# Mixture of experts, then causal attention with a null key, on one core: null value folded out of the values, and another order and routing form in the experts' stage

## The chip, the cores and the metric

The program runs on one core of a Trainium2 chip, as one launch. The metric is device time in microseconds. Before the change three runs gave 339.82 us at the median, from 338.15 to 340.21.

## The reference, cut to what matters

The input is 16 sequences of 128 tokens with 128 features. First a mixture of experts is added to it (8 experts of width 64, the two best per token, and one shared expert of width 128), then a causal attention with 16 heads of 64, one shared key and value head, and one null key in front of the keys.

```python
logits = (x @ wt.T + g @ wg.T) / 2            # one row of g per sequence
scores = softmax(logits); w, idx = top_k(scores, 2); w = w / w.sum()
y = sum over the two: w * ((leaky(x @ w_gate) * (x @ w_up)) @ w_down)
x = x + y + leaky(x @ sw_gate) * (x @ sw_up) @ sw_down

xn = ln(x); q = l2norm(xn @ Wq) * q_scale; k, v = split(xn @ Wkv)
k = l2norm([null_k, k]) * k_scale; v = [null_v, v]
sim = 8 * q @ k.T + [null_bias, rel_pos_bias]   # causal, masked
out = softmax(sim) @ v
x = x + ln(out @ Wout)
```

Since the weights of a softmax sum to one, `softmax(sim) @ v` is also `null_v + P @ (v - null_v)`, where `P` are the weights without the null key's. The relative bias comes from a small network on positions.

## The kernel before, in words

Each engine has its own list of instructions in an order written out by hand; semaphores tie them together. `PE` is TensorE, `ACT` ScalarE, `DVE` VectorE, `POOL` GpSimd, `SP` the queue that issues every DMA. The features are fp32.

**Experts' stage.** The 16 sequences form four groups of 512 tokens. A group has five chunks, four with two experts each and one with the shared expert, so there are 20 chunks. `gate_up(n)` (lines 373 and 376) makes both projections of chunk n, ScalarE applies the leaky function (754), VectorE multiplies (`gated`, 1178), GpSimd multiplies an expert's chunk by the tokens' coefficients (`weighted`, 1674), and `down(n)` (391) adds the chunk to the group's sum in PSUM. The routing makes the coefficients in two rounds: the first for group 0, the second for groups 1 to 3. In each, the logits are made with experts on partitions (346), a group's term is added (1112), they are transposed (355), `route` finds the two best in three parts (1151 to 1171), and the coefficients are transposed (361), copied (748), stored to a DRAM scratch (254) and loaded back (266), spread over 64 partitions per expert, with eight DMAs per group. All of these stand in SP's queue in order, also the weights and the tokens at the start. `hidden_T` and the network on positions lie between the chunks.

**Attention stage.** It goes batch by batch, and `step(n)` on each engine interleaves the norms and queries of batch n, the scores and exponentials of batch n-1 and the outputs of batch n-2. `scores(m, half)` writes eight heads to two PSUM banks `SB` (486); `biased_scores` (1303) adds the bias, writes the sum to SBUF and each head's smallest value to `mx`; `maxima` (1314) takes the smaller of that and the null key's logit; ScalarE makes exponentials and their sums (824); VectorE adds and inverts the sums (1323, 1332); GpSimd scales the weights (1740); TensorE transposes them (500), VectorE copies them (1340), `values` (518) multiplies by the values, ScalarE copies the outputs (871). The weights of the null key go their own way: `null_weights` on GpSimd (1730), a transposition (564), a copy (880), and a last product of the projection (579, after 578) with `nvw`, which is made once by `null_value` (585).

What a wait means for the score banks is in these lines:

```python
if half == 1:
    pe.wait_ge(e_s[0], m + 1)
    pe.wait_ge(e_s[1], m + 1)
```

## Time and profile before

| | |
|---|---|
| median of three runs | 339.82 us |
| profiled execution | 339.69 us |
| its span | 337.9 us |
| TensorE busy, mean granted clock | 293.0 us, 0.954 |
| VectorE busy | 248.6 us |
| ScalarE busy | 212.8 us |
| GpSimd busy | 143.0 us |

The span runs from the first to the last instruction. A granted clock of 1 is TensorE's full 2.4 GHz, 0.5 the lower level of 1.2 GHz. A busy time counts an instruction from its begin to its end, also where the engine is held up inside it. The experts' stage takes the first 86 us, the start of the attention the next 68, its regular turns 151, and the last two batches 33.

### The profile page before, as it was taken

What the parts mean: (1) busy time and instruction counts of PE and PEld (TensorE: products, weight loads), DVE (VectorE), ACT (ScalarE), POOL (GpSimd) and SP (SyncE); (2) the same over time, 40 slices, a digit from 0 to 9 for tenths busy, and PEclk for the clock granted to TensorE, in tenths of its full rate; (3) what the DMA queues carried; (4) which work ended last, traced back from release to release, by engine and by line L of the source; (5) the groups of instructions that cost most, each with busy time, mean ns of one, the idle gap of its engine ahead of it and who ended that gap; (6) DMA issues with size and microseconds to landing.
All of it is one profiled execution on the core that took longest, in us unless ns stands there. A gap on an engine that the chain in (4) does not pass through costs nothing.

```text
span 337.9 us, 7389 instructions
## 1 busy us (share of the span) xinstructions
PE 293.0 (87%) x1963; PEld 193.3 (57%) x1963; DVE 248.6 (74%) x1155; ACT 212.8 (63%) x839; POOL 143.0 (42%) x271
## 2 busy tenths in 40 slices
PE   3996938999895979799999999999999999999862
PEld 1433615666553656567567576675775756757642
DVE  1483623769766596878989989889898898998720
ACT  2240211222468397878888988888889888897821
POOL 2105007566202224454463644535636446355532
PEclk9997985999997699999999999999999999999987
DMA  4527057131000000000000000000000000000000
GB/s 125 156 81 233 6 137 190 46 76 53 0 3 0 0 4 1 0 19 3 9 2 9 11 0 11 10 3 8 3 11 8 4 8 3 10 0 11 10 8 8
DMA packets 21614, 10.79 MB, mean 32 GB/s; under 512 B 4139, under 2 KB 21315, under 8 KB 21573
## 3 DMA queue, kind: packets, MB, share of 16 engines
q1 hardware_dynamic: 21572, 10.32, 11.3%
q8 instruction: 16, 0.26, 0.3%
q14 instruction: 26, 0.20, 0.2%
HBM read 9.19 MB, written 1.13 MB: 31 GB/s over the span
## 4 chain that ended last, share of the span: by engine, by line
PE 53%; ACT 17%; DVE 13%; issue 7%; DMA 4%; SPq 3%; POOL 2%; POOLq 0%; ACTq 0%; DVEq 0%
ACT pr L824 11%; PE bk L578 10%; PE bk L500 6%; PE bk L486 6%; PE bq L549 5%; PE bq L391 4%; PE bk L373 4%; PE bk L376 3%; DVE nm L1314 3%; PE bk L518 3%; ACT q L854 3%; ACT oT L871 3%; SPq L266 3%; DVE ssb L1303 3%; PE bq L530 2%
## 5 line engine op out<-in xcount | busy, mean ns | idle before, releaser
L824 ACT ACTIVATE pr<-ssb,nm 128x128 f32<-128x128 f32 x256 | 98.9, 388 | 7.8 <-DVE nm L1314 7.7
L1740 POOL TENSOR_TENSOR pr<-pr,rden 128x512 f32<-128x512 f32 x64 | 66.5, 1039 | 66.3 <-DVE rden L1332 66.3
L1303 DVE CUSTOM_DVE_ANT_0 ssb<-bk,bias 128x128 f32<-128x128 f32 x256 | 58.5, 285 | 13.2 <-PE bk L486 13.1
L1340 DVE COPY pT<-bk 128x512 f32<-128x512 f32 x64 | 43.7, 682 | 6.2 <-PE bk L500 6.1
L824 ACT ACTIVATION_READ_ACCUMULATOR pr<-ssb,nm 128x1 f32 x256 | 48.1, 188 | 0.0
L500 PE MATMUL bk<-const,pr 128*128 128x128 f32 x256 | 41.7, 287 | 5.6 <-POOL pr L1740 3.8
L500 PEld LDWEIGHTS bk<-const,pr 128*128 128x128 f32 x256 | 28.6, 144 | 23.6 <-POOL pr L1740 15.1
L518 PE MATMUL bk<-pT,kvs 128*64 128x256 f32 x256 | 35.6, 399 | 2.6 <-issue 1.7
L1674 POOL TENSOR_TENSOR hh<-hh,cb 128x512 f32<-128x512 f32 x16 | 19.9, 1265 | 41.9 <-DMA cb<-coef_scratch 36.8
L486 PE MATMUL bk<-kT,qT 64*128 64x128 f32 x512 | 37.4, 286 | 0.0
L578 PE MATMUL bk<-wo,oT 128*128 128x128 f32 x256 | 33.9, 288 | 2.2 <-ACT anT L880 1.1
L486 PEld LDWEIGHTS bk<-kT,qT 64*128 64x128 f32 x512 | 31.3, 188 | 7.5 <-issue 7.5
L578 PEld LDWEIGHTS bk<-wo,oT 128*128 128x128 f32 x256 | 31.3, 200 | 5.5 <-issue 5.5
L530 PE MATMUL bq<-wq,xT 128*128 128x512 f32 x64 | 30.9, 600 | 1.4 <-DVE xa L1187 1.4
L754 ACT ACTIVATE gs<-bk 128x512 f32<-128x512 f32 x20 | 11.9, 595 | 32.0 <-PE bk L373 32.0
L391 PEld LDWEIGHTS bq<-wd,hh 128*128 128x128 f32 x160 | 21.1, 200 | 17.4 <-POOL hh L1674 10.5
L391 PE MATMUL bq<-wd,hh 128*128 128x128 f32 x160 | 22.0, 287 | 9.9 <-POOL hh L1674 9.9
L1719 POOL TENSOR_TENSOR pnd<-nm,nnl 128x8 f32<-128x8 f32 x32 | 6.5, 202 | 47.3 <-issue 27.5
L916 ACT ACTIVATE qT<-bq 128x512 f32<-128x512 f32 x32 | 18.8, 588 | 12.1 <-PE bq L549 12.1
L373 PE MATMUL bk<-xT,wg 128*128 128x512 f32 x40 | 23.7, 679 | 0.0
L518 PEld LDWEIGHTS bk<-pT,kvs 128*64 128x64 f32 x256 | 16.2, 138 | 11.6 <-issue 4.0
L376 PE MATMUL bk<-xT,wu 128*128 128x512 f32 x40 | 22.6, 648 | 0.2 <-DVE hh L1178 0.2
(178 smaller groups left out, 494.6 us busy)
## 6 DMA issues: line engine op xcount, KB each, us to landing
cb<-coef_scratch SPq DMA_DIRECT2D x32, 128.0 KB, 3.6
xa<-in_x SPq DMA_DIRECT2D x4, 256.0 KB, 3.2
biasr<-relbias_scratch SPq DMA_DIRECT2D x4, 256.0 KB, 4.2
out<-ores SPq DMA_DIRECT2D x16, 64.0 KB, 1.6
wq<-in_L_cond_Wq SPq DMA_DIRECT2D x1, 512.0 KB, 4.7
wo<-in_L_cond_Wout SPq DMA_DIRECT2D x1, 512.0 KB, 5.7
rows<-in_p_rows SPq DMA_DIRECT2D x1, 304.0 KB, 4.6
wg<-in_L_cond_w_gate SPq DMA_DIRECT2D x4, 64.0 KB, 2.6
```

The costliest lines, as they stand in the source:

```text
L373: mm(GATE[n % 2][:], wg[:, c, :], x_q, start=True, stop=True).then_inc(m_gate, 1)
L376: mm(UP[n % 2][:], wu[:, c, :], x_q, start=True, stop=True).then_inc(m_up, 1)
L391: last = mm(Y[q % 2][:, i * H:(i + 1) * H], hh[:, n % SLOTS, i * T:(i + 1) * T], wd[:, c, :], start=False, stop=(c == MC - 1), skip_group_ ...
L486: last = mm(SB[r][:, i * T:(i + 1) * T], qT[rows_r, m % 2, HG * half + i, :], kT[rows_r, m % 2, :], start=False, stop=True, skip_group_che ...
L500: last = tr(PTB[:, i * T:(i + 1) * T], pr[:, g, i, :], ident)
L518: last = mm(XB[D * r:D * r + D, w:w + 256], kvs[:, m % 2, NH + D:], pT[:, 2 * half + r, w:w + 256], start=True, stop=True)
L530: mm(bq[:, half, :], xT[:, m * T:(m + 1) * T], wq[:, half * 512:(half + 1) * 512], start=True, stop=True).then_inc(t_q[half], 1)
L578: mm(PB[:, 0:H], oT[:, m % 2, c, :], wo[:, c, :], start=(c == 0), stop=False)
L824: last = fn(pr[:, g, i, :], ssb[:, g, i, :], ACT.Exp, scale=-1.0, bias=nm[:, m % 2, h:h + 1], accum_out=rsum[:, m % 2, h:h + 1])
L1303: last = v.tensor_tensor_reduce(ssb[:, g, i, :], SB[g % 2][:, i * T:(i + 1) * T], bias[:, h, :], 1.0, 3e38, ALU.add, ALU.min, mx[:, h:h + 1])
L1340: v.tensor_copy(pT[:, g, :], PTB[:]).then_inc(c_pT[g], 1)
L1740: g_.tensor_tensor(pr[:, g], pr[:, g], by_head, ALU.mult).then_inc(e_pn[g], 1)
```

## The change

It has two parts.

The first is the null value. The null key's value is subtracted from every value (`value_differences`, GpSimd, 128x64 per batch; `values` waits for it), and is added again as a bias of the copy of the outputs. The null key's weights are then needed in the sums alone: their product on GpSimd, the transposition, the copy, the ninth product of the projection and the preparation of `nvw` go away. `biased_scores` writes a head's smallest value to the first column of that head's scores in PSUM instead of `mx`, `maxima` reads it there, and so `scores` waits for the maxima (`e_nm`) where it waited for the bias adds (`e_s`). The order of the steps on all engines is another.

The second is the experts' stage. The weights of gate and up come by six DMAs of ScalarE's queue, ahead of its table load; the tokens come first in SP's queue. The first round's logits are made with tokens on partitions, the group's term by a product with the broadcast condition, so that no bias add and no transposition is left in that round; the experts are ordered by their place in the chunk. The coefficients lie in DRAM so that a load reads long runs: 2 KB per chunk, two or four chunks at once, with two DMAs for a group (four for the first group, in halves). The loads of the third and fourth group wait for a whole group's products. The order of tokens, chunks and the second round is another.

```diff
+            load_tokens(0)
             load(const[:, C_FIRST], a["c_const"][:, C_FIRST], l_route)
             load(router[:], a["p_router"], l_route)
             load(cond[:], a["cond_64"], l_route)
-            load_tokens(0)
-            load_gate_up(0)
-            load_gate_up(1)
+            for g in range(1, NG):
+                load_tokens(g)
             for r in range(2):
                 load(masku[D * r:D * r + 1], a["mask"].rearrange("(o b) t -> o b t", o=1), l_mask)
-            load_tokens(1)
...
-            def load_coefficients(q):
...
+            def load_coefficients(q, half=None):
+                if q >= 2:
+                    sp.wait_ge(m_h, EC * (q - 1))
+                lo, hi = (0, EC) if half is None else (EC // 2 * half, EC // 2 * half + EC // 2)
+                for e in range(2):
+                    src = bass.AP(tensor=coefs.tensor, offset=((2 * q + e) * EC + lo) * GT,
+                                  ap=[[0, M], [1, (hi - lo) * GT]])
+                    sp.dma_start(cb[M * e:M * e + M, q % 2, lo:hi, :].rearrange("p c t -> p (c t)"),
+                                 src).then_inc(l_cbh if half == 0 else l_cb[q], 16)
             store_coefficients(0)
-            load_coefficients(0)
...
+            def group_logits():
+                pe.wait_ge(one["v_wt"], 4)
+                mm(LG[:, 0:32 * GB], zrow[:, 0:128], zrow[:, 0:32 * GB], start=True, stop=False, skip_group_check=True)
+                for i in range(GB):
+                    mm(LG[:, 32 * i:32 * i + E], condB[:, i, :], wgT[:, 0, 0:E], start=False, stop=False,
+                       skip_group_check=True)
+                mm(LT[:, 64:64 + B], wgT[:].rearrange("p g e -> p (g e)"), condT[:], start=True,
+                   stop=True).then_inc(one["p_gl"], 1)
             def logits(r):
                 if r == 0:
+                    pe.wait_ge(one["a_xT"], 1)
+                    for i in range(GB):
+                        last = mm(LG[:, 32 * i:32 * i + E], xT[:, i * T:(i + 1) * T], wtT[:, 0:E], start=False, stop=True,
+                                  skip_group_check=True)
+                    last.then_inc(one["p_lgT"], 1)
+                if r == 1:
                     pe.wait_ge(one["v_gl"], 1)
-                else:
...
-            pe.wait_ge(one["v_wt"], 3)
-            mm(LT[:, 64:64 + B], wgT[:].rearrange("p g e -> p (g e)"), condT[:], start=True,
-               stop=True).then_inc(one["p_gl"], 1)
+            group_logits()
             logits(0)
             gate_up(0)
-            logits_T(0)
+            tokens_T(1)
+            tokens_T(2)
+            coefficients_T(0)
+            tokens_T(3)
             gate_up(1)
-            tokens_T(1)
+            logits(1)
             gate_up(2)
-            coefficients_T(0)
-            tokens_T(2)
+            logits_T()
             gate_up(3)
-            tokens_T(3)
             gate_up(4)
-            logits(1)
+            down(0)
             gate_up(5)
-            down(0)
-            logits_T(1)
+            down(1)
             gate_up(6)
-            down(1)
+            coefficients_T(1)
+            down(2)
             gate_up(7)
-            down(2)
+            down(3)
             gate_up(8)
-            down(3)
-            coefficients_T(1)
-            gate_up(9)
             down(4)
             hidden_T(1)
-            gate_up(10)
-            down(5)
+            gate_up(9)
             pe.wait_ge(one["v_hT"], 1)
             pe.wait_ge(l_pos, L_POS)
             mm(LT[:, 0:H], phT[:], w1[:], start=True, stop=True).then_inc(one["p_h1"], 1)
+            gate_up(10)
+            down(5)
             gate_up(11)
             down(6)
+            down(7)
             gate_up(12)
-            down(7)
             down(8)
             hidden_T(2)
...
                 pe.wait_ge(c_kT, m + 1)
                 pe.wait_ge(c_qT[half], m + 1)
                 if half == 1:
-                    pe.wait_ge(e_s[0], m + 1)
-                    pe.wait_ge(e_s[1], m + 1)
+                    pe.wait_ge(e_nm[0], m + 1)
+                    pe.wait_ge(e_nm[1], m + 1)
                 elif later(m):
-                    pe.wait_ge(e_s[2], m)
-                    pe.wait_ge(e_s[3], m)
+                    pe.wait_ge(e_nm[2], m)
+                    pe.wait_ge(e_nm[3], m)
                 else:
...
                     return
+                pe.wait_ge(g_vs, m + 1)
                 pe.wait_ge(c_pT[2 * half], m + 1)
                 pe.wait_ge(c_pT[2 * half + 1], m + 1)
                 if half == 1:
                     pe.wait_ge(c_oT[0], m + 1)
                 elif later(m):
...
                 if later(m):
                     pe.wait_ge(c_out, m)
                 else:
                     pe.wait_ge(one["a_xnT"], NG)
-                    pe.wait_ge(one["v_nvw"], 1)
...
+                    last = mm(PB[:, 0:H], oT[:, m % 2, c, :], wo[:, c, :], start=(c == 0), stop=(c == PAIRS - 1))
+                last.then_inc(t_out, 1)
             def step(n):
+                queries(n, 0)
+                values(n - 2, 0)
                 queries(n, 1)
-                queries(n, 0)
                 probs_T(n - 2, 3)
                 scores(n - 1, 1)
                 values(n - 2, 1)
                 keys_values(n)
-                null_weights_T(n - 2)
                 probs_T(n - 1, 0)
                 project(n - 2)
                 queries_T(n, 0)
                 queries_T(n, 1)
                 probs_T(n - 1, 1)
                 scores(n, 0)
-                values(n - 1, 0)
                 probs_T(n - 1, 2)
...
             fn = nc.scalar.activation
+            def load(dst, src, s):
+                act.dma_start(dst, src).then_inc(s, 16)
+            weights = ((wg, "L0_cond_w_gate", "L0_cond_sw_gate"), (wu, "L0_cond_w_up", "L0_cond_sw_up"))
+            for part, (lo, hi) in enumerate(((0, 1), (1, EC))):
+                for dst, experts, _ in weights:
+                    load(dst[:, lo:hi, :].rearrange("p c (e m) -> p (c e) m", m=M),
+                         a[experts][2 * lo:2 * hi].rearrange("e h m -> h e m"), l_w[part])
+            for dst, _, shared in weights:
+                load(dst[:, EC, :], a[shared], l_w[2])
             nc.scalar.preload_act_table_set("natural_log_exp_and_others")
             def rsqrt_seed(dst, tmp, src, s, base):
...
+                   ACT.Identity, bias=nvcol[:, 0:1]).then_inc(c_oT[half], 1)
             def norm_seeds(m):
                 if not live(m):
             def step(n):
                 output(n - 3)
+                queries_T(n - 1, 1)
+                squared_queries(n, 0)
                 exps(n - 1, 0)
+                null_probs(n - 1, 0)
                 squared_queries(n, 1)
-                null_probs(n - 1, 0)
+                outputs_T(n - 2, 0)
                 exps(n - 1, 1)
-                squared_queries(n, 0)
+                keys_values(n)
                 outputs_T(n - 2, 1)
-                keys_values(n)
-                null_weights_T(n - 2)
                 norm_seeds(n)
                 exps(n - 1, 2)
                 unit_keys(n)
+                null_probs(n - 1, 1)
                 queries_T(n, 0)
                 keys_T(n)
-                null_probs(n - 1, 1)
                 output_seed(n - 2)
                 exps(n - 1, 3)
-                queries_T(n, 1)
-                outputs_T(n - 1, 0)
...
+            def by_place(ap):
+                return ap.rearrange("p (c e) -> p e c", e=2)
+            v.tensor_copy(wtT[:, 0:E].rearrange("p (e c) -> p e c", e=2), by_place(bk[0][:, 0:E])).then_inc(one["v_wt"], 1)
+            for g in range(NG):
+                last = v.tensor_copy(wgT[:, g, 0:E].rearrange("p (e c) -> p e c", e=2), by_place(bk[0][0:D, E:2 * E]))
+            last.then_inc(one["v_wt"], 1)
+            link(v.tensor_copy(ranks8[:].rearrange("p (e c) -> p e c", e=2), by_place(const[:, C_RANK:C_RANK + E])))
+            cond_all = bk[0][0:D, 2 * E:2 * E + B]
+            v.tensor_copy(condB[:], cond_all[:, 0:GB].rearrange("p (i o) -> p i o", o=1).to_broadcast(
+                [D, GB, T])).then_inc(one["v_wt"], 1)
+            v.tensor_copy(condT[:], cond_all).then_inc(one["v_wt"], 1)
+            def group_logits():
+                dve.wait_ge(one["p_gl"], 1)
+                for k, g in enumerate(ROUND[1]):
...
-                    v.tensor_tensor(coef, picked, by_batch(inverse), ALU.mult).then_inc(one["v_cf"], 1)
+                    k = len(ROUND[r])
+                    v.tensor_tensor(rt[:, 7, 0:n].rearrange("p b e -> p (b e)").rearrange(
+                                        "p (k e i) -> p i k e", k=k, e=E),
+                                    picked.rearrange("p (i k) e -> p i k e", k=k),
+                                    inverse.rearrange("p (i k o) -> p i k o", k=k, o=1).to_broadcast([128, GB, k, E]),
+                                    ALU.mult).then_inc(one["v_cf"], 1)
             def gated(n):
                 dve.wait_ge(m_up, n + 1)
...
                     last = v.tensor_tensor_reduce(ssb[:, g, i, :], SB[g % 2][:, i * T:(i + 1) * T],
-                                                  bias[:, h, :], 1.0, 3e38, ALU.add, ALU.min, mx[:, h:h + 1])
+                                                  bias[:, h, :], 1.0, 3e38, ALU.add, ALU.min, SB[g % 2][:, i * T:i * T + 1])
                 last.then_inc(e_s[g], 1)
             def maxima(m, g):
                 hs = slice(HG * g, HG * g + HG)
                 dve.wait_ge(e_s[g], m + 1)
                 dve.wait_ge(e_nl, 2 * m + 2)
-                v.tensor_tensor(nm[:, m % 2, hs], mx[:, hs], nnl[:, m % 2, hs], ALU.min).then_inc(e_nm[g], 1)
+                v.tensor_tensor(nm[:, m % 2, hs], SB[g % 2][:].rearrange("p (i t) -> p t i", t=T)[:, 0], nnl[:, m % 2, hs], ALU.min).then_inc(e_nm[g], 1)
             def sums(m, g):
...
             def step(n):
+                sums(n - 2, 3)
+                biased_null_logits(n - 1)
+                inverse_sums(n - 2, 3)
                 maxima(n - 1, 0)
                 probs_T(n - 2, 2)
                 biased_scores(n - 1, 1)
                 maxima(n - 1, 1)
+                query_norms(n, 0)
                 probs_T(n - 2, 3)
                 sums(n - 1, 0)
                 query_norms(n, 1)
                 inverse_sums(n - 1, 0)
+                biased_scores(n - 1, 3)
                 biased_scores(n - 1, 2)
                 sums(n - 1, 1)
-                query_norms(n, 0)
+                key_norm(n)
                 maxima(n - 1, 2)
-                key_norm(n)
                 scaled_norms(n)
-                biased_scores(n - 1, 3)
+                probs_T(n - 1, 0)
+                inverse_sums(n - 1, 1)
                 inverse_norms(n, 1)
                 inverse_norms(n, 2)
-                inverse_sums(n - 1, 1)
                 inverse_norms(n, 3)
+                maxima(n - 1, 3)
                 unit_queries(n, 0)
                 unit_queries(n, 1)
-                probs_T(n - 1, 0)
-                maxima(n - 1, 3)
                 output_sums(n - 2)
+                sums(n - 1, 2)
                 output_variance(n - 2)
-                null_logits(n)
-                sums(n - 1, 2)
                 inverse_sums(n - 1, 2)
                 probs_T(n - 1, 1)
+                null_logits(n)
                 biased_scores(n, 0)
-                sums(n - 1, 3)
-                inverse_sums(n - 1, 3)
-                biased_null_logits(n)
...
                 q, c = divmod(n, MC)
                 pool.wait_ge(m_hu, n + 1)
-                pool.wait_ge(l_cb[q], 32 * EC)
+                if q == 0 and c < EC // 2:
+                    pool.wait_ge(l_cbh, 32)
+                else:
+                    pool.wait_ge(l_cb[q], 32)
...
-                by_group = "p (G r i) -> p G r i"
-                g_.tensor_tensor(an[:].rearrange("p (G i r) -> p G r i", G=2, r=2),
-                                 pn[:, m % 2].rearrange(by_group, G=2, r=2),
-                                 rden[:, m % 2].rearrange(by_group, G=2, r=2), ALU.mult).then_inc(g_an, 1)
+            def value_differences(m):
+                if not live(m):
+                    return
+                pool.wait_ge(c_kv, m + 1)
+                vd = kvs[:, m % 2, NH + D:]
+                g_.tensor_tensor(vd, vd, nvrow[:], ALU.subtract).then_inc(g_vs, 1)
             def normalised_probs(m, g):
...
             def step(n):
+                value_differences(n - 2)
+                output(n - 3)
                 normalised_probs(n - 2, 3)
-                output(n - 3)
                 null_shifts(n - 1, 0)
-                null_weights(n - 2)
                 normalised_probs(n - 1, 0)
+                null_shifts(n - 1, 1)
                 normalised_probs(n - 1, 1)
-                null_shifts(n - 1, 1)
                 output_variance(n - 2)
```

## Rows read from the trace of the kernel before

**Rows 1.** Stretches: us, busy us (count) of PE, PEld, DVE, ACT, POOL, clock, DMA, GB/s.

```profile
25.30:29.59 4.29, 1.01 (x4) 0.10 (x2) 0.69 (x1) 0.46 (x1) 1.32 (x2) 1.00 0.59 174
29.59:45.50 15.91, 15.89 (x67) 9.79 (x67) 9.71 (x34) 3.72 (x9) 3.61 (x3) 0.89 0.33 93
45.50:52.07 6.57, 0.00 (x1) 0.01 (x1) 0.39 (x1) 0.00 (x0) 1.32 (x2) 0.65 0.72 179
52.07:58.00 5.93, 5.93 (x17) 3.90 (x18) 2.68 (x8) 0.41 (x2) 4.80 (x4) 0.53 0.78 200
...
86.02:153.97 67.95, 57.38 (x390) 37.32 (x388) 50.32 (x253) 48.07 (x185) 21.50 (x41) 0.92 0.01 3
153.97:304.92 150.95, 143.64 (x1122) 98.65 (x1123) 135.29 (x694) 128.63 (x540) 74.98 (x165) 1.00 0.02 6
304.92:337.90 32.98, 21.75 (x161) 16.18 (x161) 15.37 (x80) 16.83 (x72) 14.53 (x36) 0.89 0.03 9
```

**Rows 2.** Chain of waits, experts' stage: start us, us, what.

```profile
1.94 2.90 DMA xa<-in_x
...
13.42 0.20 DVE rs L1151
...
18.62 1.39 DMA coef_scratch<-cT
...
20.03 0.68 SPq L266
...
24.71 3.39 DMA cb<-coef_scratch
...
38.00 0.86 PE bk L373 x2
...
39.72 0.89 PE bq L391 x8
...
41.06 1.53 DMA coef_scratch<-cT
...
47.20 3.41 DMA cb<-coef_scratch
...
50.75 1.27 POOL hh L1674
```

**Rows 3.** Chain of waits, one turn of the attention loop.

```profile
221.81 0.27 PE bk L564
...
222.63 2.02 PE bk L578 x16
224.65 0.41 PE bk L579 x2
...
226.99 1.10 PE bk L486 x15
```

**Rows 4.** VectorE groups, 153.97 to 304.92: count, busy us, mean ns, idle before.

```profile
L1303 DVE CUSTOM_DVE_ANT_0 ssb<-bk,bias 128x128 f32<-128x128 f32 x177 | 40.5, 284 | 4.6 <-PE bk L486 4.6
...
L1314 DVE TENSOR_TENSOR nm<-mx,nnl 128x4 f32<-128x4 f32 x44 | 15.8, 360 | 1.5
...
L1303 DVE DVE_READ_ACCUMULATOR2_ANT mx<- 128x1 f32 x176 | 14.3, 81 | 0.0
L1390 DVE TENSOR_TENSOR qh<-bq,nw 128x512 f32<-128x512 f32 x22 | 14.2, 686 | 0.6 <-DVE nw L1380 0.3
```

**Rows 5.** Timeline of the same turn: start us, us, engine, line, operation.

```profile
229.54 1.04 POOL L1740 TENSOR_TENSOR pr<-pr,rden 128x512 f32<-128x512 f32 x1
229.62 0.98 DVE L1314 TENSOR_TENSOR nm<-mx,nnl 128x4 f32<-128x4 f32 x1
```

**Rows 6.** Timeline, VectorE, first round of the routing.

```profile
13.64 0.19 DVE L1152 TENSOR_TENSOR rt<-bk,rs 128x32 f32<-128x32 f32 x1
...
13.98 0.18 DVE L1154 TENSOR_TENSOR rt<-rt,const 128x32 f32<-128x32 f32 x1
```

**Rows 7.** Costliest groups of the page, ScalarE.

```profile
L824 ACT ACTIVATION_READ_ACCUMULATOR pr<-ssb,nm 128x1 f32 x256 | 48.1, 188 | 0.0
```

487 lines of the change are left out of this document (205 added, 282 removed).

## The prediction

> **What bounds the kernel now.** I read the stretches of the span first, then the chain of waits in the experts' stage, then one turn of the attention loop in the chain, and last the costs of the operations that the change touches. The reader should see three different limits.
>
> In the experts' stage the limit is a transfer. TensorE works 1.01 of the 4.29 us from 25.30, does nothing at all in the 6.57 us from 45.50, and after each gap runs at a lowered mean granted clock, 0.89 in the 15.91 us from 29.59 and 0.53 in the 5.93 us from 52.07 [rows 1]. The chain says what it waits for: coefficients go to DRAM (1.39 us), eight loads are issued one after the other at 0.65 us each (the row of 0.68 is the first; 20.03 to 24.71), the last lands 3.39 us later; the second round does the same from 41.06, and the product with the coefficients starts at 50.75 [rows 2]. Undisturbed, a chunk costs 0.86 + 0.86 + 0.89 = 2.61 us of TensorE [rows 2].
>
> In the attention stage eleven turns fill 150.95 us, 13.72 each, with TensorE busy for 143.64 and VectorE for 135.29 [rows 1]. No engine is full; the turn is a loop through three of them: projection, query and key transposes, scores, bias and maximum on VectorE, exponentials on ScalarE, outputs, null weights, projection. The maximum of 4 columns should take 0.15 us; its mean is 360 ns [rows 4], since one in four takes 0.98: it starts at 229.62 and ends at 230.60, where GpSimd's 1.04 us product of 229.54 ends (230.58) [rows 5]. Both its inputs lie in SBUF.
>
> The profiled execution took 339.69 us (span 337.9), 0.13 under the median 339.82. The sum is made against 339.7.
>
> **Experts' stage.** First round. The tokens are loaded first instead of fourth, about 1.2 us earlier than the issue at 1.94 [rows 2], of which the router's constants, now behind them, take back 0.4. Six weight loads leave SP's queue for ScalarE's; ScalarE pays about 0.5 us for each (a 0.65 us load issue is the nearest row) before its table load, so some 5 us, and its first copy comes at about 5, so this is free; if it isn't, it is 1 us. Logits by token take away a bias add of 512 columns (0.69 as for the same shape in [rows 4]), a transposition, and a wait on the group copies, and add some 18 narrow TensorE passes and a broadcast copy of 512 columns on VectorE. I bound the start of the routing at 1 to 5 us before 13.42 [rows 2] and take 3.5. The first gated product (0.69) no longer stands inside the routing, so the store comes 4.2 earlier, at 14.4 instead of 18.62. Then 1.39 for the store, two issues instead of eight for the first half (1.3), 3.39 to land and 1.27 for the product [rows 2]: 21.8. TensorE stood still from about 26.3 (25.30 + 1.01 [rows 1]); with one gate-up (1.72) fewer ahead of the first down projection it comes there at about 24.5. The stall of 3.3 us is gone.
>
> Second round. The transposition of its coefficients now stands behind chunk 6 instead of 8, 2 x 2.61 = 5.2 earlier, and the first stall (3.3) and its slow clock (15.91 x 0.11 = 1.75) are gone ahead of it: the store moves from 41.06 to about 30.8. Store 1.53, two issues 1.3, landing 3.41 to 5.6 (1 MB at the 188 GB/s or so that the slow stretches show, 179 and 200 [rows 1]), product 1.27: 38.3 to 40.5. TensorE wants it at 45.5 - 3.3 - 1.75 = 40.4. So that stall goes too, but with no margin to spare.
>
> Gone in all: 3.3 + 1.75 + 6.57 + 5.93 x 0.47 = 14.4. One thing is put in: the position network's product now follows gate-up 9 directly and waits for the gated product and a copy, about 1.1 us. **Term: -13.3**, taken as -13.5 with the two transposes saved. Ends: -8, if the second load still stalls and the clock falls with it, and -17, if the earlier start comes on top. The waits for whole groups (four products instead of one) on the third and fourth load cost nothing while the loads are 10 us ahead of their products. Bias tables, loaded after these, are not waited for now and move earlier with the rest.
>
> **Attention turn.** Three things leave the old loop: the maximum's stall, (360 - 150) x 44 / 11 = 0.84 us per turn [rows 4], since one input is now PSUM; the null weights' transposition and copy, from 221.81 to the projection at 222.63, 0.82; and their product, 0.41 [rows 3]. GpSimd's null weights give way to a difference of 64 columns, off the path. Adding the null value's column in the output copy costs nothing over a copy. One copy of 144 columns (0.28) moves ahead of the second output copy. That loop would be 13.72 - 0.84 - 0.82 - 0.41 + 0.28 = 11.9.
>
> It won't be the longest any more. VectorE is busy 135.29 / 11 = 12.30 per turn, 11.46 without the stall. In the new order the next turn's first score has to follow the first half of the unit queries; behind that only the second half (0.69), one copy of transposed probabilities of the same 512 columns (the same) [rows 4] and five small operations of 0.17, 2.2 together, lie outside the loop. So VectorE gives 9.25; from there to the end of the scores is the stretch that ran from 225.06 (224.65 + 0.41) to 228.09 (226.99 + 1.10), 3.03 [rows 3]; hops between engines some 0.4. That makes 12.7. TensorE alone needs 143.64 / 11 - 0.41 - 0.27 = 12.4. I take 12.75. **Term: 11 x 0.97 = -10.7.** Ends: 12.3 (-15.6) and 13.4 (-3.5), the latter if scores, which now wait for the maxima and not only for the bias adds, and the two-input sums that now fall under GpSimd's output product, give back 0.3 each.
>
> The maximum's new input has a price of its own. Routing does the same operation with PSUM and with SBUF as first input: 0.19 and 0.18 [rows 6], so 0.01 x 64 = 0.6 us at most; I leave it in the rounding. The Trainium skill, page "VectorE: DVE Perf Modes", section on the TRN2 errata, speaks against the change: it puts a fixed 120 cycles on a PSUM input and 58 on an SBUF one. At its 0.96 GHz that is an estimated 65 ns, 4.1 us over 64 maxima, and the sum by it would be 315.
>
> **Ends of attention.** From 86.02 to 153.97 [rows 1] three batches start up; they lose the null value's product and the same stalls in part, in a new order: -2, ends +3 and -5. After 304.92 the last two batches go through null weights with nothing beside them, 0.82 + 0.41 each [rows 3]: -2.4, ends 0 and -3.5.
>
> **Sum:** 339.7 - 13.5 - 10.7 - 2 - 2.4 = 311.1.
>
> **Rivals.**
> The turn does not shorten. For it: the holding of the score banks until the maxima, and locks that only change their victim (sums and null logits have two SBUF inputs too). Against: 0.41 + 0.82 are work removed. Time: 339.7 - 13.5 - 2.4 = 324. Chance 0.15.
> The coefficients still come late. For it: 64 rows of 8 KB are few for one load, and no row shows such a load; the second round has no margin. Against: 512-byte pieces of the same total landed in 3.4. Half of 14.4 stays: 318. Chance 0.12.
> Slower: VectorE has to write each maximum to PSUM. No row shows VectorE writing there. Now its read-out (81 ns) hides under the next head's add [rows 4]; ScalarE's comparable read-out takes 188 [rows 7]. If the write no longer overlaps, I price it at a small operation's 0.16: 256 heads x 0.16 = +41, and 352. It decides from (28.6 + 3.4) / 256 = 0.125 us per head. Even at the 0.107 that lies between 188 and 81 the kernel would be at 338. Against: the next head's add, which hides the read-out, is 284 ns long [rows 4], so a write may double and still be covered. Chance 0.04.
> The gains cancel against new waits in attention's start and the experts' stage, 337 to 343: 0.03.
>
> **Numbers.** Forecast 0.66: 311, its own range 302 to 318. The 8-in-10 range takes in the two rivals of the same sign at its top and the ends of the terms below: 301 to 324. About 1% (3.4 us) is what can be told from no change. Faster 0.92, the same 0.03, slower 0.05.
>
> **What would show it.** After: no TensorE gap before the first down projection and at most 2 us before the sixth; SP's issues of coefficients 10 instead of 32; stage ends at about 72; maxima of 0.15 to 0.2 us without exception; projections 12.75 apart; read-out rows near 81 ns, still under the next head's add. I am wrong in the turn if projections stay 13.4 or more apart, in the first stage if the product with the sixth chunk's coefficients waits beyond 42, and in sign if the starts of two heads' adds lie 0.125 us further apart than before.

## The result and the profile after the change

The changed kernel takes 320.77 us (median of 4 runs, 317.46 to 321.31), the kernel before, measured beside it, 339.31. The ratio is 0.9435, 95% interval 0.9364 to 0.9506. The time lies in the range of 301 to 324 and 9.8 us above the predicted 311. The profiled execution took 320.68 (span 318.9). One execution among all those behind the times below, 323.48 us with the plain output copy, was slow and is left out of that run's time.

Stretches of the changed kernel, cut at the first down projection, the first queries, the third projection and the fourteenth; columns as in [rows 1].

```profile
0.00:27.01 27.01, 20.60 (x70) 11.86 (x70) 13.21 (x46) 7.21 (x13) 6.81 (x9) 1.00 0.61 152
27.01:78.23 51.22, 48.49 (x240) 30.95 (x239) 42.01 (x96) 12.97 (x33) 25.56 (x21) 1.00 0.43 101
78.23:144.27 66.04, 54.97 (x361) 35.81 (x361) 49.34 (x252) 46.97 (x179) 21.00 (x40) 0.90 0.01 3
144.27:288.74 144.47, 137.24 (x1090) 95.00 (x1090) 127.95 (x694) 129.61 (x528) 75.58 (x166) 1.00 0.02 7
288.74:318.90 30.16, 18.49 (x153) 13.64 (x153) 15.29 (x73) 17.29 (x70) 14.40 (x35) 0.96 0.03 8
```

In the kernel before the first queries start at 88.68, the third projection at 153.97. So the four terms of the sum came out like this (spans):

| Term | before | after | change | predicted | miss |
|---|---|---|---|---|---|
| experts' stage, to the first queries | 88.68 | 78.23 | -10.45 | -13.5 | +3.05 |
| start of attention, to the third projection | 65.29 | 66.04 | +0.75 | -2 | +2.75 |
| eleven turns | 150.95 | 144.47 | -6.48 | -10.7 | +4.22 |
| last batches | 32.98 | 30.16 | -2.82 | -2.4 | -0.42 |
| sum | 337.9 | 318.9 | -19.0 | -28.6 | +9.6 |

**The gaps of the experts' stage are gone**, as forecast. The timeline shows the second round's transposition, store, loads and product, and the down projection that uses it (start, us, engine, line, operation):

```profile
33.54 0.33 SPq L237 DMA_DIRECT2D coef_scratch<-cT  x1
35.07 2.37 SPq L248 DMA_DIRECT2D cb<-coef_scratch  x4
...
42.12 0.30 PEld L427 LDWEIGHTS bk<-w,phT 128*128 128x128 f32 x2 [1.81 <-DVE phT L1230]
42.13 0.49 PE L427 MATMUL bk<-w,phT 128*128 128x128 f32 x2 [0.98 <-DVE phT L1230]
42.44 3.72 POOL L1653 TENSOR_TENSOR hh<-hh,cb 128x512 f32<-128x512 f32 x3 [13.29 <-DMA cb<-coef_scratch]
44.58 0.97 PEld L386 LDWEIGHTS bq<-wd,hh 128*128 128x128 f32 x8 [0.23 <-issue]
44.58 1.16 PE L386 MATMUL bq<-wd,hh 128*128 128x128 f32 x8
```

GpSimd's product starts at 42.44 and its first piece is done before TensorE comes for it at 44.58; before, TensorE stood still up to the product at 50.75 [rows 1, 2]. The granted clock is 1.00 throughout, where [rows 1] had 0.89 and 0.53. Ten load issues take the place of 32. The one new wait, 0.98 us for the position network, was priced at 1.1.

**VectorE in the attention loop**, the groups that answer to [rows 4] (count, busy us, mean ns, idle before), 144.27 to 288.9:

```profile
L1284 DVE CUSTOM_DVE_ANT_0 ssb<-bk,bias 128x128 f32<-128x128 f32 x176 | 44.7, 314 | 6.9 <-PE bk L480 6.9
...
L1284 DVE DVE_READ_ACCUMULATOR2_ANT bk<- 128x1 f32 x176 | 24.7, 140 | 0.0
...
L1295 DVE TENSOR_TENSOR nm<-bk,nnl 128x4 f32<-128x4 f32 x44 | 7.0, 158 | 0.6
L1393 DVE TENSOR_TENSOR nnl<-nnt,rows 128x8 f32<-128x8 f32 x22 | 5.0, 270 | 0.0
```

The maxima take 158 ns instead of 360, none of the 64 more than 203. But the add is 314 ns instead of 284 and the read-out, which now goes to PSUM, 140 instead of 81.

### The profile page after: what moved, and what is told of

It is laid out like the page before. It is cut to its first block, busy times and chain, and to the rows that moved or that the text cites. A ratio compares the mean times of both kernels' runs of the same rounds, so it can differ in the third digit from the quotient of the medians.

```text
span 318.9 us, 7195 instructions
## 1 busy us (share of the span) xinstructions
PE 279.8 (88%) x1910; PEld 187.3 (59%) x1910; DVE 247.8 (78%) x1157; ACT 214.1 (67%) x823; POOL 143.4 (45%) x270
## 4 chain that ended last, share of the span: by engine, by line
PE 67%; DVE 17%; issue 9%; ACT 2%; POOL 1%; DMA 1%; SPq 0%; POOLq 0%; DVEq 0%; ACTq 0%
PE bk L480 10%; PE bk L494 8%; PE bk L513 8%; PE bq L525 8%; PE bk L564 8%; PE bq L544 6%; PE bq L386 4%; PE bk L368 4%; PE bk L371 4%; DVE ssb L1284 3%; PE bk L475 3%; DVE bk L1284 2%; PE bk L536 2%; DVE pT L1321 1%; DMA cond<-in_cond 1%
## 5 line engine op out<-in xcount | busy, mean ns | idle before, releaser
L1284 DVE CUSTOM_DVE_ANT_0 ssb<-bk,bias 128x128 f32<-128x128 f32 x256 | 65.2, 314 | 13.9 <-PE bk L480 13.6
L1321 DVE COPY pT<-bk 128x512 f32<-128x512 f32 x64 | 44.1, 689 | 12.7 <-PE bk L494 12.4
L494 PEld LDWEIGHTS bk<-const,pr 128*128 128x128 f32 x256 | 30.0, 146 | 18.1 <-POOL pr L1711 15.0
L564 PE MATMUL bk<-wo,oT 128*128 128x128 f32 x256 | 32.4, 280 | 8.8 <-issue 8.8
L564 PEld LDWEIGHTS bk<-wo,oT 128*128 128x128 f32 x256 | 29.8, 191 | 12.6 <-issue 12.6
L1284 DVE DVE_READ_ACCUMULATOR2_ANT bk<- 128x1 f32 x256 | 35.9, 140 | 0.0
L525 PE MATMUL bq<-wq,xT 128*128 128x512 f32 x64 | 34.6, 631 | 1.4 <-DVE xa L1168 1.4
L852 ACT ACTIVATE oT<-bk,nvcol 128x512 f32<-128x512 f32 x32 | 21.8, 681 | 4.7 <-PE bk L513 4.7
L835 ACT ACTIVATE q<-bq 128x512 f32<-128x512 f32 x32 | 18.9, 589 | 8.5 <-PE bq L525 8.4
L544 PE MATMUL bq<-const,qh 128*128 128x128 f32 x128 | 22.0, 305 | 2.4 <-DVE qh L1371 2.0
L1328 DVE TENSOR_REDUCE ss<-q 128x8 f32<-128x512 f32 x32 | 21.6, 679 | 2.9 <-ACT q L835 2.9
```

The source lines that it names most:

```text
L494: last = tr(PTB[:, i * T:(i + 1) * T], pr[:, g, i, :], ident)
L525: mm(bq[:, half, :], xT[:, m * T:(m + 1) * T], wq[:, half * 512:(half + 1) * 512], start=True, stop=True).then_inc(t_q[half], 1)
L544: last = tr(bq[:, half, c * T:(c + 1) * T], qh[:, 2 * cc:2 * cc + 2, :].rearrange("p h d -> p (h d)"), ident)
L564: last = mm(PB[:, 0:H], oT[:, m % 2, c, :], wo[:, c, :], start=(c == 0), stop=(c == PAIRS - 1))
L852: fn(oT[:, m % 2, 4 * half:4 * half + 4, :].rearrange("p c t -> p (c t)"), XB[:], ACT.Identity, bias=nvcol[:, 0:1]).then_inc(c_oT[half], 1)
L1284: last = v.tensor_tensor_reduce(ssb[:, g, i, :], SB[g % 2][:, i * T:(i + 1) * T], bias[:, h, :], 1.0, 3e38, ALU.add, ALU.min, SB[g % 2][:, ...
```

## The experiments

All are edits of the changed kernel or of one another; ratios are to the kernel before, measured beside each. Two numbers are read from each trace besides the time: the distance of the projections (the turn) and the stretch from the first queries to the third projection (the start).

**The front: router constants first.**

```
+ load(const first part); load(router); load(cond)
  load_tokens(0)
- load(const first part); load(router); load(cond)
```

> The changed kernel with one edit: the router's constants, the router and the condition are issued ahead of the first tokens, as they were before. In the changed kernel TensorE's first transposition starts at 5.43 instead of 3.20, waiting for the condition (issued at 2.17, landed 3.2 us later), and from 27 us on TensorE has no stall longer than 1.4 us, so a later start should pass one to one to the stage's end (first queries at 78.23). Theory S (the order on SP's queue and the tokens in front of the condition make the late start): the first transposition comes at 3.3 to 3.9, the first queries at 76.2 to 76.8, the time is 1.5 to 2.1 us under the changed kernel's 320.7 (318.6 to 319.2). Rival W (it is the second queue, ScalarE's weights, that slows every early transfer): the first transposition stays behind 4.6, and the time is within 0.7 of 320.7. Rival B (the start is covered: the stage is set by the coefficients after all): the transposition is early, but the first queries stay at 78.0 to 78.4.

Measured: 318.44 us, ratio 0.9365 (0.9339 to 0.939). The condition arrives earlier, but then the tokens are missing:

```profile
3.99 0.27 PE L308 MATMUL bk<-const,router 8*128 8x8 f32 x1 [3.99 <-DMA cond<-in_cond]
...
6.16 1.11 PE L317 MATMUL bq<-const,xa 128*128 128x128 f32 x4 [1.78 <-DMA xa<-in_x]
```

The first down projection stays at 27.08, the first queries at 78.39: theory S misses for the stage. The 2.3 us came from elsewhere: the start of attention took 63.42 instead of 66.04, with not one instruction of it changed. What differs there is TensorE's clock. The changed kernel, 114 to 122 and 130 to 138, and then this run, same stretches (the number after the counts in brackets is the granted clock):

```profile
114.00:122.00 8.00, 7.34 (x44) 4.81 (x43) 4.43 (x17) 4.93 (x17) 2.48 (x7) 0.79 0.01 3
130.00:138.00 8.00, 6.58 (x41) 4.57 (x42) 3.94 (x23) 4.44 (x17) 3.47 (x10) 0.79 0.03 8
```

```profile
114.00:122.00 8.00, 7.20 (x49) 4.28 (x50) 5.63 (x25) 5.55 (x18) 3.62 (x9) 1.00 0.01 3
130.00:138.00 8.00, 6.97 (x51) 4.21 (x51) 5.46 (x28) 5.45 (x22) 4.33 (x12) 1.00 0.03 9
```

In its trace the changed kernel falls to the lower level (1.2 GHz) three times in the start, once near 95 as this run does and twice more. Its four executions fit that: three with a mean granted clock of 0.975 or 0.976 took 320.68 to 321.31, the one with 0.986, the mean of this run too, took 317.46. So some 3 us of the median hang on two drops that three of its executions seem to have and one not.

**The accumulator back in SBUF**, without and with the maxima read from there.

```
- ..., ALU.add, ALU.min, SB[g % 2][:, i * T:i * T + 1])
+ ..., ALU.add, ALU.min, mx[:, h:h + 1])
  second run, also: v.tensor_tensor(nm..., mx[:, hs], nnl..., ALU.min)
```

> The changed kernel, but each head's accumulator is written to SBUF instead of PSUM, while the operation that takes the maxima still reads a PSUM column with the null logits, with the same waits (so it no longer takes the true maximum: that part is left out). In the changed kernel the heads' adds start 0.2475 us apart (314 ns, read-out 140), before 0.212 (284, 81). Theory P (the write to PSUM costs 0.035 us a head, and the eight heads between the two halves of scores lie on the loop): heads 0.21 apart, the projections 12.80 to 12.95 apart instead of 13.15, the start of attention (first queries to the third projection, 66.0) 0.5 to 1.7 shorter, the time 2.5 to 5 under 320.7. Rival O (TensorE's own order fills the stretch between the two halves of scores, 3.8 us of work there, so VectorE's price is covered): heads 0.21 apart, projections 13.10 to 13.15, the time within 1 of 320.7.

> The same as the run before it, but the maxima are taken from the SBUF accumulators, as before the change (the computation is whole again): both inputs of that operation lie in SBUF. The difference to the run before it is the hold alone, in which VectorE's two-SBUF-input operations end with GpSimd's. The prediction put that hold at 0.84 us a turn. Theory H (it is on the path): one maximum in four takes 0.6 to 1 us, and the projections lie 0.4 to 0.9 further apart than in the run before it; against the changed kernel -0.1 to +0.6 a turn, so the time 320 to 327. Rival N (in the new order the maxima rarely meet a GpSimd product, or their stalls fall into VectorE's idle time): projections within 0.1 of the run before it.

Measured: 313.85 (0.9222, 0.9195 to 0.9249) and 312.77 (0.9207, 0.917 to 0.9244). The heads, first in the changed kernel, then in the first of the two:

```profile
202.27 0.32 DVE L1284 CUSTOM_DVE_ANT_0 ssb<-bk,bias 128x128 f32<-128x128 f32 x1
202.52 0.14 DVE L1284 DVE_READ_ACCUMULATOR2_ANT bk<- 128x1 f32 x1
202.52 0.32 DVE L1284 CUSTOM_DVE_ANT_0 ssb<-bk,bias 128x128 f32<-128x128 f32 x1
```

```profile
197.41 0.29 DVE L1285 CUSTOM_DVE_ANT_0 ssb<-bk,bias 128x128 f32<-128x128 f32 x1
197.62 0.08 DVE L1285 DVE_READ_ACCUMULATOR2_ANT mx<- 128x1 f32 x1
197.62 0.29 DVE L1285 CUSTOM_DVE_ANT_0 ssb<-bk,bias 128x128 f32<-128x128 f32 x1
```

Starts are 0.25 apart with the write to PSUM and 0.21 without. The turn falls from 13.13 to 12.83 in both, 3.4 us in eleven; the start falls to 62.5 and 61.7, with one clock drop instead of three. Theory P holds for the turn; the time fell more than it allowed, by the drops. Beside the run with the constants first, which has one drop too, the start is 1.0 shorter (62.46 for 63.42) and the time 4.6, both within what theory P allowed. The hold by GpSimd, theory H, misses: with two SBUF inputs the maxima take 186 ns in the mean, and the turn is the same to 0.01.

```profile
L1296 DVE TENSOR_TENSOR nm<-mx,nnl 128x4 f32<-128x4 f32 x43 | 8.0, 186 | 0.6
```

**A plain output copy.**

```
- ACT.Identity, bias=nvcol[:, 0:1])
+ ACT.Copy)
```

> The changed kernel with the copy of the outputs as a plain copy, without the null value's column (that addition is left out). In the changed kernel this copy takes 681 ns, before 589, and its second one ends the 0.55 us in which TensorE waits for each projection. Theory C (0.09 us a copy on the path): copies of 0.59, the wait ahead of the projection 0.46, projections 13.05 apart, the last batches 0.2 to 0.4 shorter, the time 1.0 to 2.2 under 320.7. Rival N (another wait takes its place at once): projections 13.15, the time within 0.5 of 320.7.

Measured: 318.36 (0.9386, 0.9328 to 0.9445), copies of 590 ns, the turn 13.15: theory C misses. The two executions with a mean clock of 0.984 took 317.78 and 318.36, the one with 0.975 took 321.55, no less than the changed kernel at 0.986 and 0.975. The chain of waits tells why. In the changed kernel it names TensorE alone in such a turn; here, with the copy 0.09 shorter, it runs through VectorE's heads and small operations, at the same pace (from 201.9 to 209.8):

```profile
by line: issue 29.2%; DVE ssb L1284 28.8%; DVE bk L1284 16.5%; DVE ss L1328 9.4%; DVE nnl L1393 4.8%; DVE den L1304 3.2%; DVE nm L1295 2.2%; DVE rden L1313 2.1%; PE bk L480 1.5%; DVE pT L1321 1.3%; DVE k L1336 1.1%; DVEq L1294 0.3%; DVEq L1
```

TensorE's wait ahead of the projection falls from 0.55 to 0.37 us, and behind the projection a new wait for VectorE's unit queries comes in:

```profile
196.63 2.02 PE L564 MATMUL bk<-wo,oT 128*128 128x128 f32 x16 [0.37 <-issue]
198.86 0.66 PE L544 MATMUL bq<-const,qh 128*128 128x128 f32 x4 [0.21 <-DVE qh L1371]
```

Less time for each head shortened the turn, less time for the copy did not. So in the changed kernel the longest loop goes through VectorE, by little: with the shorter heads of the SBUF runs TensorE's own order is the limit, 12.27 us busy and 0.56 idle in a turn of 12.83.

**Earlier release of the score banks**, on the second SBUF run.

```
- pe.wait_ge(e_nm[0], m + 1); pe.wait_ge(e_nm[1], m + 1)
+ pe.wait_ge(e_s[0], m + 1);  pe.wait_ge(e_s[1], m + 1)
  (and the same for e_nm[2], e_nm[3])
```

> Built on the run with the maxima in SBUF (projections 12.82 apart, 312.8 us): the scores wait again for the bias adds alone, as before the change, instead of for the maxima, so each pair of score banks comes free about 0.2 us earlier. Theory R (the late release, which the prediction priced at 0.3 us a turn in its upper end, is on the path): projections 12.5 to 12.7, the time 309 to 311.5. Rival N (in that run TensorE's operation ahead of the second half of scores, the transposition of the last probabilities at 212.06, waits for GpSimd's product that ends at 212.01, after the banks are nearly free): projections 12.80 to 12.85, the time within 1 of 312.8.

Measured: 313.65 (0.9261, 0.9223 to 0.9298), turn 12.83. Rival N: holding the banks until the maxima costs nothing.

**Mask products ahead of the projection**, on the run before.

```
  probs_T(n - 1, 0)
+ score_masks(n, 0)
  project(n - 2)
  ...
- scores(n, 0)
+ scores(n, 0, masks=False)
```

> The run m3_early_banks, and in the attention loop TensorE does the two mask products of the next scores (0.43 us) ahead of the projection instead of behind the transposes, in the 0.55 us in which it waits there for the output copy. Theory O (TensorE's own work in its order plus this one wait makes the turn: 12.49 busy and 0.55 to 0.65 idle in the changed kernel): the work leaves the path behind the projection and the turn shortens by 0.3 to 0.45, to 12.4 to 12.5, the time 308 to 309.5. Rival V (the loop through VectorE's key and query norms ends later than TensorE: the query transposes would wait for the unit queries instead): projections 12.75 to 12.85, a new wait in front of the query transposes.

Measured: 311.64 (0.9191, 0.9158 to 0.9224), turn 12.67, between the two. The wait ahead of the projection shrank to 0.17, and GpSimd's queue became the limit:

```profile
209.67 0.19 POOL L1739 TENSOR_TENSOR onw<-onw 128x1 f32<-128x1 f32 x1
209.97 0.29 POOL L1741 TENSOR_SCALAR nmr<-omv,onw 128x1 f32<-128x1 f32 x1
210.22 0.32 POOL L1709 TENSOR_TENSOR kvs<-kvs,nvrow 128x64 f32<-128x64 f32 x1
```

The difference ends at 210.54; TensorE's values product starts at 210.59.

**The weights behind the table load, and the whole front.**

```
  f2: + preload_act_table_set(...) ahead of ScalarE's six weight loads
  f1: the same, the router constants first, and
- tokens_T(0); group_logits()
+ group_logits(); tokens_T(0)
```

> The changed kernel with one edit: ScalarE loads its function table first and issues the six weight loads behind it, 1.3 us later. Putting the constants first moved the condition's landing from 5.4 to 4.0 but the tokens' from before 5.8 to 6.2, and the first queries stayed at 78.4. Theory W (the weights on the second queue slow the first loads): the first transposition at 4.2 to 4.9, the transposes of the tokens end 0.5 to 1 earlier, the first queries at 77.2 to 77.8. Rival S (order on SP's queue alone): first transposition 5.2 to 5.5, first queries 77.9 to 78.5. The total can move by another 1.2 us for each clock drop that the start of attention loses or gains, so the verdict is read from the stage.

> The changed kernel with three edits of its front: the router's constants and condition ahead of the tokens, the weights' issues behind the table load, and the group logits (2.45 us of TensorE) ahead of the first tokens' transposes, in the time in which TensorE waits for them. Theory E (the stage is TensorE's own work from its first operation on, so that an earlier start passes to its end): the logits end 1.5 to 2.5 earlier than in the changed kernel (there 11.65), the first queries at 76.0 to 77.0, 1.2 to 2.2 earlier. Rival B (the stage's end is set by the coefficients' way through DRAM or by the second half's loads): logits early, first queries at 77.8 to 78.4, and a stall of TensorE ahead of a down projection.

Measured: 319.65 (0.9431, 0.9388 to 0.9473) and 320.97 (0.945, 0.94 to 0.95). First transposition at 5.95 and 4.01, first down projection at 26.86 and 27.35, first queries at 78.11 and 78.78. Theory W misses, and so does E. In the second run TensorE starts 1.4 us earlier and is no further at the first gate-up: it waits 1.49 for VectorE's copies and 0.69 for ScalarE's, and its first products run at half their later pace (as they do in both kernels).

```profile
4.01 0.27 PE L308 MATMUL bk<-const,router 8*128 8x8 f32 x1 [4.01 <-DMA cond<-in_cond]
...
5.89 0.28 PE L323 MATMUL bk<-zrow 1*128 1x128 bf16 x1 [1.49 <-DVE condT L1074]
6.10 1.87 PE L325 MATMUL bk<-wgT,condB 64*128 64x8 f32 x8
...
10.15 1.87 PE L335 MATMUL bk<-wtT,xT 128*128 128x8 f32 x8 [0.69 <-ACT xT L718]
11.88 2.05 PE L368 MATMUL bk<-xT,wg 128*128 128x512 f32 x2
```

The first gate product takes 2.05 here and 1.02 later, twice the time, though the profile's clock column reads 1.00; why stays open. Rival B is right about the time, but not for the reason it gave: no down projection waits. TensorE waits earlier, 0.43 us at 17.58, for the routing's result.

**Without the eight narrow passes.**

```
- for i in range(GB):
-     mm(LG[:, 32 * i:32 * i + E], condB[:, i, :], wgT[:, 0, 0:E], ...)
```

> The changed kernel without the eight narrow TensorE passes that put the group's share into the first logits (that share is left out). The prediction named them and gave them no price in the stage's end. In the changed kernel they take 1.87 us from 7.54, from 27 us on TensorE has next to no stall in the stage, and the way from the first down projection (27.01) to the first queries (78.23) was 51.2 to 51.6 us in each of the runs of the front. Theory T (TensorE's work is the stage, so passes cost what they take): first down at 25.2 to 25.7, first queries at 76.3 to 76.9. Rival B (the first coefficients' way, or the half rate at which the first matrix products run until some 15 us, takes the gain back): first down at 26.5 to 27.2 and first queries at 77.7 to 78.4. The total also moves by about 1.2 us with each clock drop in the start of attention, so the stage decides.

Measured: first down projection at 26.00, first queries at 77.38, 1.0 and 0.85 earlier: between the theories, about half of the 1.87 us. The other half went into a longer wait for the routing, 1.32 us (shown further down). The time, 321.51 (0.949, 0.9465 to 0.9515), does not show the gain: all four executions had a low mean clock (0.970 to 0.975), and the traced one the three drops.

**TensorE kept busy in the start**, on the run with the masks.

```
+ fill(5)          # 128x512 products into the projection's idle bank
  probs_T(0, 0)
+ fill(3)
  queries_T(1, 0)
```

> The run w1_masks_early with eight products that nobody reads (128x512 floats into the projection's bank, 0.43 us each), five ahead of the first transposition of probabilities, where TensorE stands still for 2.72 us (92.3 to 95.0), and three ahead of the second batch's query transposes, where it stands for 1.52 us. In that run the granted clock is at half from about 95 to 102 behind these gaps, and TensorE's operations there take twice their time. Theory C (the drop follows from the gaps and costs time): the clock stays at 1.00 there, first queries to third projection 59.5 to 61.5 instead of 62.5, the time 1 to 3 us under 311.6, mean granted clock of the run 0.99 or more. Rival N (the drop comes anyway, or VectorE sets the pace there): 62.3 to 62.8, the time within 0.7 of 311.6. If the products only delay the probabilities: 63 or more.

Measured: 311.66 (0.9204, 0.9182 to 0.9227). The clock stayed at 1.00, but each product took 0.86 us (two records of 0.43), so the eight outlasted the gaps and delayed what followed: start 62.07. The two effects nearly cancel; no theory was met.

**The differences a step earlier on GpSimd**, on the run with the masks.

```
- value_differences(n - 2)
- output(n - 3)
  normalised_probs(n - 2, 3)
+ output(n - 3)
+ value_differences(n - 1)
```

> The run w1_masks_early with GpSimd's queue in another order in the attention loop: the values less the null value's are formed a step earlier instead of first in the step that needs them, and the last probabilities go ahead of the output's two sums. In w1_masks_early TensorE's wait ahead of the projection shrank from 0.55 to 0.17, but the turn only from 12.82 to 12.66; its values product at 210.59 starts right behind that difference (210.22 to 210.54), which stands behind five operations of the output's scale. The prediction had put the difference off the path. Theory G (GpSimd's queue took the place of the wait that was removed): projections 12.3 to 12.5, the time 308 to 310. Rival V (VectorE's way from the scores to the second half's maxima, 3.6 us, is as long): projections 12.60 to 12.70, the time within 0.8 of 311.6.

Measured: 310.19 (0.916, 0.9125 to 0.9194), turn 12.53: GpSimd's queue was the limit, and the size is just outside theory G's range (12.5 and 310). The traced execution has a second clock drop near 117, and its start took 63.44.

**All of it, with five fill products that fit the gaps** (three, one, and one ahead of the first projection).

> The run w2_differences_early with five products that nobody reads in the start of attention, each 0.86 us long as measured in d1_fill_start, three where TensorE stands still for 2.7 us, one where it stands for 1.5 and one ahead of the first projection, where it stands for 1.1, so that they delay nothing. In d1_fill_start the eight of them kept the granted clock at 1.00 but took 6.9 us, some 3.2 more than the gaps, and the start of attention came to 62.1 instead of 62.5. Theory C (a drop of the clock in the start costs 1 to 2.5 us): first queries to third projection 59.5 to 61.0 instead of 63.4, the clock 1.00 from 90 to 120, the turn as before 12.5, the time 306.5 to 308.8. Rival N (fewer products leave the drop, or the start is paced by VectorE whatever the clock): 62 or more, the time 309.3 to 311.

Measured: 307.74 us (306.61 to 310.69), ratio 0.9099 (0.9032 to 0.9166). The start takes 59.93, the turn 12.53. The granted clock of this stretch, 1.00 now, was 0.60 in the run without the products:

```profile
94.00:102.00 8.00, 7.34 (x52) 4.30 (x51) 6.72 (x28) 5.61 (x23) 3.75 (x6) 1.00 0.00 0
```

Theory C holds in the trace and for the median. The start is 3.5 us shorter than in the run it is built on, whose trace had two drops, and 2.6 shorter than in the run with the masks (62.49), which had one. The fourth execution, 310.69, had a mean clock of 0.949, so the products do not keep the clock up every time. This version beats both kernels: 9% under the one before, and 13 us under the change. The Trainium skill, page "TensorE: Matmul & The Clock Gate", section "Why this matters for your kernels", advises against longer idle gaps of TensorE between its bursts of work, because the clock falls back after them; the traces agree: behind gaps of 2.72 and 1.07 us the clock fell to 0.60, and with both filled in part it stayed at 1.00.

## Why the prediction came out as it did

The direction and the end of the two gaps in the first stage were right. The last batches came out near their number (-2.82 for -2.4), in part by luck: their granted clock rose from 0.89 to 0.96, which no term held, and the dearer read-out took 0.6 back (29.52 with the write in SBUF). The sum missed by 9.6 because of its three other terms.

**Experts' stage, 3.05 too much.** Both gaps went, and the clock losses behind them. The step that failed is "it comes there at about 24.5", TensorE's arrival at the first down projection: it came at 27.01, 2.5 later. The sum took away one gate-up and added nothing for what the new front does. Its first transposition starts at 5.43 (before 3.20): the condition, issued at 2.17 beside the loads of a second queue, takes 3.22 us to land (before 1.6). And the narrow passes, named without a price, take 1.87 us for eight and 1.87 for eight more. Removing eight of them brought 1.0 forward. Starting TensorE earlier brought nothing, in two runs: the routing started at 11.57 and 12.06 there, and at 11.69 here.

The routing missed too (11.69 for a gain of 3.5 to 9.9, the store 17.86 for 14.4, the product 24.17 for 21.8), and this did cost TensorE time. The transposition of its result, at 17.25, stands in TensorE's order ahead of the first down projection, and TensorE waits 0.53 us for it. From there to that projection it is 9.76 us here and 9.77 to 9.88 in the four other runs of the front. One operation of the routing with two SBUF inputs was held until GpSimd's conversion of the masks ended at 13.93; before, that conversion ran from 6.28 to 10.14, ahead of the routing. First the changed kernel, then the run without the eight passes, where the routing starts 2.07 us earlier but is held twice (start, us, engine, line, operation):

```profile
10.07 3.86 POOL L1643 TENSOR_SCALAR maskn<-masku 1x2048 bf16<-1x2048 uint8 x2 [9.65 <-DMA masku<-in_mask_BxS_bf]
12.25 1.73 DVE L1130 TENSOR_TENSOR rt<-rt,ranks 128x32 f32<-128x32 f32 x1
17.25 0.28 PE L356 MATMUL bk<-const,rt 128*32 128x128 f32 x1 [0.53 <-DVE rt L1148]
```

```profile
10.81 3.91 POOL L1640 TENSOR_SCALAR maskn<-masku 1x2048 bf16<-1x2048 uint8 x2 [10.38 <-DMA masku<-in_mask_BxS_bf]
11.29 1.45 DVE L1133 TENSOR_TENSOR rt<-rt,rs 128x32 f32<-128x32 f32 x1
13.21 1.54 DVE L1136 TENSOR_TENSOR rt<-rt,rs 128x32 f32<-128x32 f32 x1
16.23 0.28 PE L353 MATMUL bk<-const,rt 128*32 128x128 f32 x1 [1.32 <-DVE rt L1145]
```

No run moves the mask conversion; by the wait in the changed kernel, an estimate of what that would give there is 0.5 us at most.

By its own mark the prediction was wrong here: the product with the sixth chunk's coefficients came at 42.44, past the 42 it named, as these loads took 6.6 us in the median to land, for 3.41 to 5.6; yet TensorE wanted it only at 44.58. Why the first loads land so late was not settled: the weights back on SP's queue were not tried.

**Attention turn, 13.13 for 12.75.** The step that failed is the read-out, "near 81 ns, still under the next head's add", entered at nothing. It takes 140 ns, and each head 0.035 us more; with the write back in SBUF the turn is 12.83. That is 3.4 of the 4.2 us; the other 0.8 is the 0.08 by which 12.75 was short. The place of the loss was the one that the slower rival named, VectorE's write to PSUM. Its price was 0.035 a head, far from the 0.125 from which it decides, so the sign stood. That 12.75 lies so near 12.83 is in part luck: its loop ran through VectorE, with TensorE alone at 12.4, while in the SBUF runs TensorE's order sets the pace with 12.27 of work and the wait of 0.56 for the output copy, which the prediction left out of that loop.

**The hold by GpSimd** was rightly seen and wrongly credited. The maxima lost their 0.84 us as forecast, but not through the PSUM input: read from SBUF in the new order they cost no turn. The order removed the hold, so the PSUM accumulator paid 0.035 a head for nothing. The hold did change its victim in part, as the first rival said: the biased null logits went from 170 to 270 ns. With the write in SBUF they take 160, so the timing decides here too.

**Start of attention, +0.75 for -2.** The step that failed is the -2 itself: it had no clock in it, nor the dearer read-out, which costs 1.0 here. The two extra drops cost 2.6, by the run that kept everything else and took 63.42, or -1.9; the run with the weights behind the table load, also with one drop, took 62.78. What makes them come in most executions and not in all stays open; idle stretches of TensorE are there either way (1.07 and 0.87 us ahead of the second drop, 1.08 and 0.88 in the run without it).

**Entries that held:** the later release of the banks (12.83 both ways), the null value's addition in the copy (92 ns longer, not free by itself, but without effect on the turn while VectorE set its pace), GpSimd's difference off the path, as long as VectorE was slower.

**The rule weighed in the prediction.** The maxima take 161 ns in the median, from PSUM in the changed kernel and from SBUF in the second run with the accumulator there, so the price from [rows 6], next to nothing, was right. The Trainium skill, page "VectorE: DVE Perf Modes", section on the TRN2 errata, gives a PSUM input 62 cycles more; no row here shows it for this operation. The 4.1 us by that page would have covered part of the miss for another reason than the one found: the output side was dear.

## What to carry to other kernels

Before an operand is moved to PSUM to escape a hold, see whether a new order of the instructions escapes it already, and price the write side as well as the read side. A saving on one engine is worth the distance to the next loop: here VectorE, TensorE's order and GpSimd's queue lay within 0.6 us of a 13 us turn. In a stretch with idle TensorE, price the clock: write down what one drop costs (here 1.0 to 2.6 us) beside every estimate, and think of products that fill the gap and no more. And when loads are put in another order, look at what the later ones set off: here the masks came later, and GpSimd's work on them fell on the routing.

## What the runs showed of the hardware

- VectorE's read-out of an accumulator takes 140 ns into PSUM and 81 into SBUF; the starts of successive adds lie 0.25 and 0.21 us apart.
- ScalarE's copy of 512 columns from PSUM takes 681 ns with a per-partition bias and 590 without.
- A VectorE operation of 32 columns with two SBUF inputs, 0.19 us otherwise, took 1.73, 1.45 and 1.54 us beside GpSimd's mask conversions and ended 0.03 to 0.05 us behind them.
- Executions of one kernel differ in their mean granted clock (0.975 and 0.986) and by 3.3 us in time. Products that nobody reads kept the granted clock at 1.00 (2.4 GHz) in a traced stretch where it stood at 0.60 without them.
- TensorE's first products of the kernel took twice their later time (2.05 and 1.02 us) in a stretch whose granted clock reads 1.00.
